# First-layer products of the first chunk of experts inside the norm before them, with attention's tail tiles and gated rows kept longer

## The chip, the cores and the metric

The kernel runs on one core of one Trainium2 chip. The metric is device time in microseconds (us) of one execution; three runs of the kernel before are given by their median. A profile is one execution recorded by the hardware. The engines are named as in its rows: PE is TensorE's matmuls and PEld its weight loads, DVE is VectorE, ACT is ScalarE, POOL is GpSimd, SP is SyncE, which issues most DMAs.

## The reference, cut to what matters

A decoder of two layers works on x of 32 batches x 56 steps x 128 features, 1792 rows in all. Each layer has three sublayers (a state-space or scan layer, an attention over a context of 32 x 1500 x 128, and a mixture of eight experts), and behind each comes x = layernorm(x + sublayer(x)). The change lies at the end of the first layer's attention and in the experts behind it:

```python
    x = _layernorm(x + _L0_attn_ref(x, ...), axis=-1)
    x = _layernorm(x + _L0_xattn_ref(ctx_1024, x, mask_BxS2_bk0, ...), axis=-1)   # ... @ W_out + b_out at its end
    x = _layernorm(x + _L0_ffn_ref(x, L0_ffn_router_w, L0_ffn_w1, L0_ffn_w2), axis=-1)
    x = _layernorm(x + _L1_attn_ref(x, ...), axis=-1)                              # the mamba layer

    # in _L0_ffn_ref, T = 1792 rows, E = 8 experts of width W = 128, TOP_K = 2
    router_logits = jnp.einsum('td,ed->te', xf, router_w)
    router_probs = jax.nn.sigmoid(router_logits.astype(jnp.float32))
    top_w, sel = jax.lax.top_k(router_probs, TOP_K)
    top_w = top_w / (top_w.sum(axis=-1, keepdims=True) + 1e-20)
    h = jnp.einsum('td,edw->etw', xf, W1e)
    a = jnp.square(jax.nn.relu(h))
    y = jnp.einsum('etw,ewd->etd', a, W2e)
    cw = jnp.zeros((T, E), dtype=x.dtype).at[jnp.arange(T)[:, None], sel].set(top_w)
    out = jnp.einsum('etd,te->td', y, cw)
```

All eight experts are computed for every row; the routing enters as the weight cw.

## The kernel before, in words

The program is written engine by engine: each stage opens a block in which every engine has its own list of instructions, and semaphores order them between engines. A block ends in a barrier of all engines, so the next block starts when the slowest engine is done. The 1792 rows are 16 tiles of 112 rows (two batches), in NC = 4 chunks of TPC = 4 tiles; a chunk seen from the feature side is CH = 448 columns.

`stage_attention` runs attention over the context and leaves `att`. Its last part is `stage_norm` with the name "bn". Over the chunks this norm does four things. TensorE turns att to features (helper `heads_to_features`, banks `ps`, ScalarE and VectorE copy them to `aT`), adds x and the output projection of attention into the banks `y` (`project`, L870), and later transposes the normalised rows (L316) and multiplies them with the router's weights (L323). VectorE computes statistics and normalises (L336 to L361). ScalarE takes the square roots (L394), copies the transposed chunk to `xT` (L408), loads the Sigmoid's table early with a small call on `warm` (L418), and at the end computes the routing probabilities of all chunks at once (L421). TensorE's loop runs over c from 0 to 6: at step c it projects chunk c, transposes chunk c - 2 and does the router product of chunk c - 3. In this call the transposed chunks and router products share the banks of `y` (narrow).

`stage_experts0` is the next block. It gives its products, squares and projections as functions to `stage_weighed`. Product n (0 to 31; chunk n // 8, expert n % 8) is one 128 x 128 by 128 x 448 fp32 multiplication (L1712), which the profile shows as two matmuls; it goes to bank n % 4 of `ph` and waits for the Relu of product n - 4. ScalarE takes a Relu of it (L1719) and squares the even units (L1722), GpSimd squares the odd ones (L1727). With LEAD = 2, TensorE does the products of chunks 0, 1 and 2, then the second-layer projections of chunk 0 (L1735), then the products of chunk 3, then the projections of chunks 1 to 3. VectorE first computes the routing weights (`route`, L1488 to L1536) from the probabilities, then weighs each projection into `z` (L1648), takes statistics, and normalises for the mamba layer behind it. SyncE loads that layer's weights in the meantime.

The four banks of `ps` and the four of `y` are all that the norm has; in the experts' stage `ph` takes four and `pj` four.

## Time and profile before

| | us |
|---|---|
| median of 3 runs (lowest, highest) | 1194.47 (1193.82, 1195.43) |
| the profiled execution's own time | 1189.86 |
| its span, first to last instruction | 1188.1 |
| mean granted TensorE clock, share of full speed | 0.914 |
| PE busy, PEld busy | 995.3 (84%), 744.6 (63%) |
| DVE, ACT, POOL busy | 965.4 (81%), 692.6 (58%), 605.3 (51%) |

The shares are averages over many stages. For this change the stretch from 674.36 (the norm's first matmul) over 695.97 (the experts' first product) to 775.24 (the mamba layer's first product) is what to look at, about 101 us of the span. A granted clock of 1.00 is 2.4 GHz, 0.50 is 1.2 GHz; a value between is a stretch with both.

### The profile page before, as it was taken

How to read it: one execution, taken by the hardware profiler on the slowest of the kernel's cores; microseconds unless marked ns; L12 is line 12 of the kernel's file. 1: busy time of each engine (PE TensorE's matmuls, PEld its weight loads, DVE VectorE, ACT ScalarE, POOL GpSimd, SP SyncE). 2: the span in 40 equal slices, each digit the busy share in tenths (PEclk: the TensorE clock that was granted, in tenths of full speed). 3: DMA queues.
4: the chain of work that ended last, by engine and by line, in shares of the span. 5: the costliest groups of instructions: out<-in, count | busy, mean ns of one | idle time of the engine just before them, and what ended most of it. 6: DMA issues, size and time to landing. Idle time of an engine off the chain costs nothing. (4 is left out here: it accounts for less than half of the span.)

```text
span 1188.1 us, 22007 instructions
## 1 busy us (share of the span) xinstructions
PE 995.3 (84%) x8207; PEld 744.6 (63%) x8207; DVE 965.4 (81%) x1835; ACT 692.6 (58%) x1474; POOL 605.3 (51%) x824
## 2 busy tenths in 40 slices
PE   8889996576799999999999899682677787878796
PEld 6555653254699999999999767531233333556655
DVE  6999999746699889889887456867899999677575
ACT  5677674054466666666665363366666566267553
POOL 5500000012797887887885332010999999425370
PEclk8699999788799999999999989887699898889989
DMA  3000000030311211111200010000200000000001
GB/s 77 2 1 1 2 1 1 1 113 8 136 45 63 78 70 66 76 70 64 77 28 1 1 25 1 1 1 0 68 1 0 1 0 1 1 1 3 2 1 31
DMA packets 18762, 33.34 MB, mean 28 GB/s; under 512 B 5200, under 2 KB 13888, under 8 KB 18656
## 3 DMA queue, kind: packets, MB, share of 16 engines
q1 hardware_dynamic: 18144, 31.89, 8.1%
q8 instruction: 65, 1.06, 0.4%
q14 instruction: 41, 0.34, 0.1%
q10 hardware_dynamic: 512, 0.05, 0.0%
HBM read 31.02 MB, written 0.92 MB: 27 GB/s over the span
## 5 line engine op out<-in xcount | busy, mean ns | idle before, releaser
L2289 POOL TENSOR_TENSOR m_h_in<-m_dtu,m_bs 128x896 f32<-128x896 f32 x64 | 131.8, 2083 | 56.8 <-ACT m_bs L2310 56.8
L817 DVE SCALAR_TENSOR_TENSOR l0r_u<-l0r_u,l0r_a_col 128x1024 f32<-128x1024 f32 x110 | 136.4, 1284 | 3.6 <-ACT l0r_u L724 3.5
L1198 POOL TENSOR_TENSOR bl_sc<-bl_sc,bl_topall 125x1456 f32<-125x1456 f32 x32 | 105.2, 3289 | 59.6 <-ACT bl_topall L1361 59.6
L2366 DVE TENSOR_TENSOR_SCAN m_hs<-msp_da,m_h_in 128x896 f32<-128x896 f32 x64 | 129.0, 2017 | 6.0 <-ACT msp_da L2328 5.4
L724 ACT ACTIVATE l0r_u<-l0r_pu 128x512 f32<-128x512 f32 x218 | 108.9, 644 | 28.1 <-PE l0r_pu L624 28.1
L624 PE MATMUL l0r_pu<-l0r_xs,l0r_eb 32*128 32x256 f32 x896 | 105.4, 446 | 6.0 <-ACT l0r_u L724 3.9
L1436 PE MATMUL bl_pS<-b_qw,bl_xcT 128*125 128x112 f32 x768 | 104.0, 278 | 0.0
L910 POOL MEMSET bq_lT<- 128x256 f32 x1 | 0.3, 312 | 189.3 <-POOLq L542 189.3
L624 PEld LDWEIGHTS l0r_pu<-l0r_xs,l0r_eb 32*128 32x128 f32 x896 | 72.4, 202 | 38.1 <-ACT l0r_u L724 28.1
L2248 PE MATMUL msp_py<-m_hc,ident 128*128 128x448 f32 x192 | 93.3, 616 | 3.2 <-DVE mg_gT L2357 3.2
L1368 ACT ACTIVATE bl_sq<-bl_pX 125x512 f32<-125x512 f32 x96 | 57.2, 596 | 62.9 <-PE bl_pX L1425 34.6
L1436 PEld LDWEIGHTS bl_pS<-b_qw,bl_xcT 128*125 128x125 f32 x768 | 91.5, 189 | 0.0
L1425 PE MATMUL bl_pX<-b_mk,bl_xcT 128*125 128x128 f32 x768 | 91.2, 276 | 0.0
L1425 PEld LDWEIGHTS bl_pX<-b_mk,bl_xcT 128*125 128x125 f32 x768 | 88.1, 191 | 0.2 <-ACT bl_xcT L1306 0.2
L1276 DVE TENSOR_REDUCE bl_top<-bl_sc 125x112 f32<-125x1456 f32 x32 | 86.3, 2696 | 1.5 <-DVE bl_sc L1256 0.5
L1256 DVE TENSOR_TENSOR bl_sc<-bl_pS,bl_inv 125x448 f32<-125x448 f32 x96 | 59.1, 620 | 27.0 <-PE bl_pS L1436 27.0
L2328 ACT ACTIVATE msp_da<-m_dt,mw_alog 128x440 f32<-128x440 f32 x128 | 75.2, 624 | 2.2 <-DVE m_hs L2366 2.0
L1290 DVE TENSOR_REDUCE bl_ss<-bl_sq 125x8 f32<-125x512 f32 x96 | 62.7, 682 | 13.9 <-ACT bl_sq L1368 9.9
L822 DVE TENSOR_SCALAR l0r_u<-l0r_u 128x1024 f32<-128x1024 f32 x112 | 72.3, 690 | 0.0
L1213 POOL TENSOR_SCALAR b_xc<-b_xc,bl_rstd,bl_shift 125x128 f32<-125x128 f32 x160 | 69.0, 448 | 1.7
L1213 POOL TENSOR_SCALAR bl_more<-bl_more,bl_rstd,bl_shift 125x128 f32<-125x128 f32 x160 | 69.0, 448 | 1.7
L1306 ACT ACTIVATE bl_xcT<-bl_pX 128x500 f32<-128x500 f32 x96 | 52.7, 584 | 19.9 <-PE bl_pX L1408 19.8
(406 smaller groups left out, 2411.5 us busy)
## 6 DMA issues: line engine op xcount, KB each, us to landing
b_xc<-in_ctx SPq DMA_DIRECT2D x16, 750.0 KB
bl_more<-in_ctx SPq DMA_DIRECT2D x16, 750.0 KB
x_tm<-in_x SPq DMA_DIRECT2D x1, 896.0 KB, 8.8
cw_cT<-in_ctx_headT SPq DMA_DIRECT2D x1, 896.0 KB, 4.6
out_dram<-x_tm SPq DMA_DIRECT2D x4, 224.0 KB, 2.5
l0r_xr<-in_x SPq DMA_DIRECT2D x4, 192.0 KB, 4.8
w_up<-in_L_ffn_w SPq DMA_DIRECT2D x1, 512.0 KB, 4.1
w_down<-in_L_ffn_w SPq DMA_DIRECT2D x1, 512.0 KB, 5.3
```

The lines of the kernel that those rows point to most:

```text
L624: last = pe.matmul(out, eb[rows, half, j0 + j, :, :], x, start=True, stop=True)
L724: act.activation(u[:, c % RC, :, :, at:at + 2 * B].rearrange("p t r x -> p (t r) x"), pu[:, n % NPU, :].rearrange("p (a x) -> p a x", x=2 ...
L817: ve.scalar_tensor_tensor(state(c, i, r), prev, a_col[:, :], state(c, i, r), ALU.mult, ALU.add).then_inc(s["step"], 1)
L1198: pool.tensor_tensor(sc[0:KP, n % 3, :, :], sc[0:KP, n % 3, :, :], over(topall[0:KP, n % 2, :].unsqueeze(1), [KP, KT + 1, QR]), ALU.subtra ...
L1213: last = pool.tensor_scalar(context(n)[:, t, :], context(n)[:, t, :], rstd[:, b, t:t + 1], shift[:, b, t:t + 1], ALU.mult, ALU.add)
L1276: ve.tensor_reduce(top[0:KP, n % 2, :], sc[0:KP, n % 3, :, :].rearrange("p k q -> p q k"), AX, ALU.max).then_inc(s["top"], 1)
L1425: last = pe.matmul(pX[0:KP, u, r * D:(r + 1) * D], xcT[:, n % 2, at], mk[:, :], start=True, stop=True)
L1436: last = pe.matmul(pS[0:KP, u, r * QR:(r + 1) * QR], xcT[:, n % 2, t * KP:(t + 1) * KP], qw[:, n, :], start=False, stop=(r == KS - 1))
L2248: last = pe.matmul(py[:, half, 0:CH], core.ident[:, :], of[:, half, :], start=(st == 0), stop=(st == DS - 1))
L2289: pool.tensor_tensor(h_in[:, n % NI, :, :], dtu[:, k % 2, :, :], both_halves(bs[:, n % NB, :]), ALU.mult).then_inc(s["db"], 1)
L2328: act.activation(da[:, n % 2, half * CH:(half + 1) * CH].rearrange("p (b t) -> p b t", t=L)[:, :, 1:L], dt[:, half, span(k)].rearrange("p ...
L2366: ve.tensor_tensor_scan(hs[:, n % NS, :, :].rearrange("p h q -> p (h q)"), da[:, n % 2, 0:H2 * CH], h_in[:, n % NI, :, :].rearrange("p h q ...
```

## The change

Four edits belong together. (1) `attention_tail` allocates aT, wout, bout and att in a scope of their own that lasts to the end of the mamba layer, and the gated rows of the first scan last as long; the norm "bn" is no longer called in `stage_attention`, but in `stage_experts0`, where the experts' tiles exist. (2) There, `ph` serves `heads_to_features` in place of its own banks, and the first eight products (EARLY = E: chunk 0) are made in the norm: TensorE makes two at each of its steps 3 to 6, behind the router product. ScalarE takes their Relus behind the copies of its own steps and squares the even units; the last two Relus and squares come behind the Sigmoid, by a new hook "last" in `stage_norm`. GpSimd gets the four odd squares in the norm's block. (3) In the experts' block the products, Relus and squares begin with unit 8. (4) The mamba scan's small buffers `bs` and `cs` are no tiles of their own but views of xT and of the mamba layer's xnT.

```diff
--- before.py
+++ after.py
@@ -419,6 +419,8 @@
                 if router is not None:
                     act.wait_ge(logits.sem, logits(NC))
                     act.activation(core.prob[:, :, :].rearrange("p (c r) e -> p c (r e)", c=NC), xt[0:T2, :, CH:CH + TPC * E], ACT.Sigmoid)
+                if beside and "last" in beside:
+                    beside["last"](act)
 
             if beside and "sync" in beside:
                 @block.sync
@@ -841,7 +843,7 @@
 LP = 64
 
 
-def stage_attention(core, gated_projection):
+def stage_attention(core, gated_projection, tail):
 
 
 
@@ -854,24 +856,30 @@
         qw = sb("qw", [D, B, QR])
         latS = sb("latS", [L, B, HB, L])
         vl = sb("vl", [P, NT, HB, VW])
-        aT = sb("aT", [HB * DH, T])
-        wout = sb("wout", [HB * DH, D])
-        bout = sb("bout", [T2, D])
+        wout, bout, att = tail.wout, tail.bout, tail.att
         negmask = sb("negmask", [P, KT, KP], BF16)
         onehot = sb("onehot", [P, B, QR], BF16)
         xc = sb("xc", [KP, NX0, KT, D])
         loads = [core.sem(f"b_load{x}") for x in range(NX)]
         stage_latents(core, gated_projection, mk, mv_ext, qw, latS, vl, wout, bout, negmask, onehot, xc, loads)
-        with scope(core, "bm") as (sb2, _):
-            att = sb2("att", [P, B, DH])
-            with scope(core, "bl") as (sb3, psum3):
-                stage_context(core, sb3, psum3, mk, mv_ext, qw, latS, vl, att, bout, negmask, onehot, xc, loads)
-            def project(pe, n, out):
-                return pe.matmul(out, aT[:, n * T2:(n + 1) * T2], wout[:, :], start=False, stop=True)
-
-            with scope(core, "bh") as (_, psum4):
-                stage_norm(core, "bn", project=project, outT=by_batch(core.xT), router=core.route0, narrow=True,
-                           beside=heads_to_features(core, psum4("ps", [P, 4, 512]), att, aT))
+        with scope(core, "bl") as (sb3, psum3):
+            stage_context(core, sb3, psum3, mk, mv_ext, qw, latS, vl, att, bout, negmask, onehot, xc, loads)
+
+
+@dataclass
+class AttentionTail:
+
+
+    aT: object
+    wout: object
+    bout: object
+    att: object
+
+
+def attention_tail(core, ctx):
+
+    sb, _ = ctx.enter_context(scope(core, "bo"))
+    return AttentionTail(aT=sb("aT", [HB * DH, T]), wout=sb("wout", [HB * DH, D]), bout=sb("bout", [T2, D]), att=sb("att", [P, B, DH]))
 
 
 def context_in(core):
@@ -1690,7 +1698,7 @@
                         next_rows(c - 1)
 
 
-def stage_experts0(core):
+def stage_experts0(core, tail):
 
     nc, d = core.nc, core.dram
     NB = 4
@@ -1705,26 +1713,72 @@
             c, e = n // E, n % E
             return c, e, hidden[:, e, c * CH:(c + 1) * CH]
 
+        EARLY = E
+
+        def product(pe, n):
+            if n >= NB:
+                pe.wait_ge(rects, n - NB + 1)
+            pe.matmul(ph[:, n % NB, 0:CH], w1[:, n % E, :], core.xT[:, n // E * CH:(n // E + 1) * CH], start=True,
+                      stop=True).then_inc(up, 1)
+
         def products(pe, c):
-            for n in range(c * E, (c + 1) * E):
-                if n >= NB:
-                    pe.wait_ge(rects, n - NB + 1)
-                pe.matmul(ph[:, n % NB, 0:CH], w1[:, n % E, :], core.xT[:, c * CH:(c + 1) * CH], start=True,
-                          stop=True).then_inc(up, 1)
+            for n in range(max(c * E, EARLY), (c + 1) * E):
+                product(pe, n)
+
+        def positive(act, n):
+            act.wait_ge(up, n + 1)
+            act.activation(unit(n)[2], ph[:, n % NB, 0:CH], ACT.Relu).then_inc(rects, 1)
+
+        def square(act, n):
+            act.wait_ge(rects, n + 1)
+            act.activation(unit(n)[2], unit(n)[2], ACT.Square).then_inc(even, 1)
 
         def squares(act):
-            for n in range(NC * E + 1):
+            for n in range(EARLY, NC * E + 1):
                 if n < NC * E:
-                    act.wait_ge(up, n + 1)
-                    act.activation(unit(n)[2], ph[:, n % NB, 0:CH], ACT.Relu).then_inc(rects, 1)
-                if n and n % 2:
-                    act.wait_ge(rects, n)
-                    act.activation(unit(n - 1)[2], unit(n - 1)[2], ACT.Square).then_inc(even, 1)
+                    positive(act, n)
+                if n % 2:
+                    square(act, n - 1)
+
+        def odd_square(pool, n):
+            pool.wait_ge(rects, n + 1)
+            pool.tensor_tensor(unit(n)[2], unit(n)[2], unit(n)[2], ALU.mult).then_inc(odd, 1)
 
         def odd_squares(pool):
-            for n in range(1, NC * E, 2):
-                pool.wait_ge(rects, n + 1)
-                pool.tensor_tensor(unit(n)[2], unit(n)[2], unit(n)[2], ALU.mult).then_inc(odd, 1)
+            for n in range(EARLY + 1, NC * E, 2):
+                odd_square(pool, n)
+
+        def attention_projection(pe, n, out):
+            return pe.matmul(out, tail.aT[:, n * T2:(n + 1) * T2], tail.wout[:, :], start=False, stop=True)
+
+        turning = heads_to_features(core, ph, tail.att, tail.aT)
+
+        def early_products(pe, c, y, kept):
+            if 3 <= c < NC + 3:
+                for n in range(2 * (c - 3), 2 * (c - 2)):
+                    product(pe, n)
+
+        def beside_roots(act, c, y):
+            turning["scalar"](act, c, y)
+            if c >= 3:
+                for n in range(2 * (c - 3), 2 * (c - 2)):
+                    positive(act, n)
+            if c >= 4:
+                square(act, 2 * (c - 4))
+
+        def behind_sigmoid(act):
+            for n in range(2 * (NC - 1), EARLY):
+                positive(act, n)
+            for n in range(2 * (NC - 2), EARLY, 2):
+                square(act, n)
+
+        def early_odd_squares(pool):
+            for n in range(1, EARLY, 2):
+                odd_square(pool, n)
+
+        stage_norm(core, "bn", project=attention_projection, outT=by_batch(core.xT), router=core.route0, narrow=True,
+                   beside={"ahead": turning["ahead"], "early": turning["early"], "vector": turning["vector"], "tensor": early_products,
+                           "scalar": beside_roots, "last": behind_sigmoid, "gpsimd": early_odd_squares})
 
         def project(pe, c, n, half, out):
             if n % TPC == 0 and half == 0:
@@ -2176,8 +2230,8 @@
         hs = sb("hs", [P, NS, H2, CH])
         hc = sb("hc", [P, NV, H2, CH])
         hcp = sb("hcp", [P, 2, H2, CH])
-        bs = sb("bs", [P, NB, CH])
-        cs = sb("cs", [P, 2, CH])
+        bs = core.xT[:, :].rearrange("p (n q) -> p n q", q=CH)
+        cs = m.xnT[:, :].rearrange("p (n q) -> p n q", q=CH)
         UNITS = NC * DS
         names = "bcopied dtu decay zeroed wideb widec db scan hc hc_pool ccopied summed summed_pool out".split()
         s = {n: core.sem(f"ms_{n}") for n in names}
@@ -2770,11 +2824,11 @@
         expert_weights(core)
         with ExitStack() as mamba:
             with lent_semaphores(core):
-                with ExitStack() as gated_scope:
-                    gated_projection = stage_scan(core, gated_scope)
-                    stage_attention(core, gated_projection)
+                gated_projection = stage_scan(core, mamba)
+                tail = attention_tail(core, mamba)
+                stage_attention(core, gated_projection, tail)
                 mamba_weights(core, mamba)
-                stage_experts0(core)
+                stage_experts0(core, tail)
             with ExitStack() as causal:
                 causal_weights(core, causal)
                 with ExitStack() as gated_scope:
```

TensorE from the norm's second transposed chunk to the experts' first projections, before. bn_y are the norm's banks, f_ph the products' banks, f0r_pj the projections'; L297 is the end of the norm's block:

```order
L316 MATMUL bn_y<-ident,x_tm 128x112 x4
L323 MATMUL bn_y<-w_route,xT 112x8 x4
L316 MATMUL bn_y<-ident,x_tm 128x112 x4
L323 MATMUL bn_y<-w_route,xT 112x8 x4
L316 MATMUL bn_y<-ident,x_tm 128x112 x4
L323 MATMUL bn_y<-w_route,xT 112x8 x8
L297 UNCONDITIONAL_BRANCH
L1595 UNCONDITIONAL_BRANCH
L1712 MATMUL f_ph<-xT,w_up 128x448 x24
L1735 MATMUL f0r_pj<-w_down,f_hidden 112x128 x32
L1712 MATMUL f_ph<-xT,w_up 128x448 x8
```

The same place in the change:

```order
L323 MATMUL bn_y<-w_route,xT 112x8 x4
L1721 MATMUL f_ph<-xT,w_up 128x448 x2
L316 MATMUL bn_y<-ident,x_tm 128x112 x4
L323 MATMUL bn_y<-w_route,xT 112x8 x4
L1721 MATMUL f_ph<-xT,w_up 128x448 x2
L323 MATMUL bn_y<-w_route,xT 112x8 x4
L1721 MATMUL f_ph<-xT,w_up 128x448 x2
L297 UNCONDITIONAL_BRANCH
L1603 UNCONDITIONAL_BRANCH
L1721 MATMUL f_ph<-xT,w_up 128x448 x16
L1789 MATMUL f0r_pj<-w_down,f_hidden 112x128 x32
L1721 MATMUL f_ph<-xT,w_up 128x448 x8
```

The row of 24 products behind the block's end is 16 now; the other eight stand in pairs behind the router products (L323), of which the first pair stands just ahead of the rows shown.

ScalarE from the last square root of the norm to the experts' first Relus, before. xT is the transposed chunk, w_prob the routing probabilities, f_hidden the experts' hidden units:

```order
L394 ACTIVATE bn_std<-bn_mv,eps_ln 112x4
L408 ACTIVATE xT<-bn_y 128x448
L418 ACT_TABLE_LOAD
L418 ACTIVATE bn_warm<-eps_ln 112x1
L408 ACTIVATE xT<-bn_y 128x448 x2
L421 ACTIVATE w_prob<-bn_y 112x128
L297 UNCONDITIONAL_BRANCH
L1613 UNCONDITIONAL_BRANCH
L1719 ACTIVATE f_hidden<-f_ph 128x448 x2
L1722 ACTIVATE f_hidden<-f_hidden 128x448
```

The same place in the change, up to the end of the norm's block:

```order
L1730 ACTIVATE f_hidden<-f_ph 128x448 x2
L418 ACT_TABLE_LOAD
L418 ACTIVATE bn_warm<-eps_ln 112x1
L408 ACTIVATE xT<-bn_y 128x448
L1730 ACTIVATE f_hidden<-f_ph 128x448 x2
L1734 ACTIVATE f_hidden<-f_hidden 128x448
L408 ACTIVATE xT<-bn_y 128x448
L1730 ACTIVATE f_hidden<-f_ph 128x448 x2
L1734 ACTIVATE f_hidden<-f_hidden 128x448
L421 ACTIVATE w_prob<-bn_y 112x128
L1730 ACTIVATE f_hidden<-f_ph 128x448 x2
L1734 ACTIVATE f_hidden<-f_hidden 128x448 x2
```

Two Relus (L1730) now stand ahead of the table load, two Relus and a square (L1734) ahead of the last copy and again ahead of the Sigmoid (L421), and two Relus and two squares follow it.

GpSimd across the two blocks in the change (before, the first of these rows was not there and the last was x16):

```order
L1745 TENSOR_TENSOR f_hidden<-f_hidden 128x448 x4
L297 UNCONDITIONAL_BRANCH
L1591 UNCONDITIONAL_BRANCH
L1593 MEMSET f0r_earlier 112x64
L1596 AFFINE_SELECT f0r_earlier<-f0r_earlier 112x64
L1599 MEMSET mw_wbc 128x256
L1600 MEMSET mw_bcb 128x1
L1745 TENSOR_TENSOR f_hidden<-f_hidden 128x448 x12
```

The four odd squares of chunk 0 stand in front of the norm's end now.

## Rows read from the trace of the kernel before

**Rows 1.** Busy time by stretch: us, PE, PEld, DVE, ACT, POOL (instructions), PEclk, DMA

```profile
674.36:687.95 13.59, 12.80 (x112) 12.12 (x112) 9.35 (x47) 6.72 (x19) 0.00 (x0) 1.00 0.01 2
687.95:695.93 7.98, 6.04 (x33) 5.89 (x32) 2.81 (x9) 3.52 (x7) 0.00 (x1) 0.58 0.01 2
695.93:699.42 3.49, 3.45 (x5) 1.85 (x6) 2.97 (x4) 0.64 (x2) 0.78 (x4) 0.50 0.38 56
699.42:715.79 16.37, 16.37 (x44) 8.16 (x44) 6.47 (x9) 15.62 (x33) 10.25 (x11) 1.00 0.16 32
715.79:730.95 15.16, 14.59 (x91) 11.19 (x90) 7.79 (x28) 6.89 (x15) 4.24 (x6) 1.00 0.00 1
730.95:775.24 44.29, 28.27 (x200) 25.56 (x199) 36.61 (x156) 11.70 (x30) 0.68 (x1) 0.84 0.00 1
...
688.00:689.00 1.00, 0.01 (x1) 0.00 (x0) 1.00 (x4) 0.98 (x3) 0.00 (x0) 1.00 0.00 0
689.00:690.00 1.00, 0.62 (x4) 0.63 (x5) 0.96 (x4) 0.99 (x2) 0.00 (x0) 0.59 0.00 0
```

**Rows 2.** TensorE's timeline: start, us, engine, line, operation, [idle before <- releaser]

```profile
686.70 0.60 PE L316 MATMUL bn_y<-ident,x_tm 112*128 112x112 f32 x4 [0.32 <-DVE x_tm L361]
687.14 0.86 PE L323 MATMUL bn_y<-w_route,xT 128*112 128x8 f32 x8
689.38 1.01 PE L316 MATMUL bn_y<-ident,x_tm 112*128 112x112 f32 x4 [1.37 <-DVE x_tm L361]
690.18 1.53 PE L323 MATMUL bn_y<-w_route,xT 128*112 128x8 f32 x8
691.56 0.99 PE L316 MATMUL bn_y<-ident,x_tm 112*128 112x112 f32 x4
692.34 3.02 PE L323 MATMUL bn_y<-w_route,xT 128*112 128x8 f32 x16
695.97 19.99 PE L1712 MATMUL f_ph<-xT,w_up 128*128 128x448 f32 x48 [0.61 <-PEq L297]
715.79 4.53 PE L1735 MATMUL f0r_pj<-w_down,f_hidden 128*112 128x128 f32 x40
...
723.86 6.18 PE L1712 MATMUL f_ph<-xT,w_up 128*128 128x448 f32 x16
```

**Rows 3.** ScalarE's timeline over the norm's end and the stage's start

```profile
685.42 0.53 ACT L408 ACTIVATE xT<-bn_y 128x448 f32<-128x448 f32 x1
...
688.10 0.52 ACT L408 ACTIVATE xT<-bn_y 128x448 f32<-128x448 f32 x1
688.63 1.28 ACT L418 ACT_TABLE_LOAD   x1
689.93 0.20 ACT L418 ACTIVATE bn_warm<-eps_ln 112x1 f32<-112x1 f32 x1
690.42 0.54 ACT L408 ACTIVATE xT<-bn_y 128x448 f32<-128x448 f32 x1 [0.29 <-PE bn_y L316]
692.58 0.54 ACT L408 ACTIVATE xT<-bn_y 128x448 f32<-128x448 f32 x1 [1.62 <-PE bn_y L316]
695.39 0.28 ACT L421 ACTIVATE w_prob<-bn_y 112x128 f32<-112x128 f32 x1 [2.27 <-PE bn_y L323]
697.83 0.54 ACT L1719 ACTIVATE f_hidden<-f_ph 128x448 f32<-128x448 f32 x1 [2.16 <-PE f_ph L1712]
...
699.77 0.57 ACT L1722 ACTIVATE f_hidden<-f_hidden 128x448 f32<-128x448 f32 x1
```

**Rows 4.** VectorE's timeline: the norm's end, the routing's end, two weighings

```profile
689.44 1.36 DVE L361 TENSOR_SCALAR x_tm<-bn_y,bn_mv,bn_rstd 112x128 f32<-112x128 f32 x4
...
705.87 0.29 DVE L1536 TENSOR_TENSOR f0r_used<-f0r_used,f0r_total 112x128 f32<-112x128 f32 x1
716.96 0.35 DVE L1648 SCALAR_TENSOR_TENSOR f0r_z<-f0r_pj,f0r_used,x_tm 112x128 f32<-112x128 f32 x1 [10.79 <-PE f0r_pj L1735]
...
730.95 0.35 DVE L1648 SCALAR_TENSOR_TENSOR f0r_z<-f0r_pj,f0r_used,x_tm 112x128 f32<-112x128 f32 x1 [5.92 <-PE f0r_pj L1735]
```

**Rows 5.** GpSimd's timeline: the first odd square

```profile
699.96 0.93 POOL L1727 TENSOR_TENSOR f_hidden<-f_hidden 128x448 f32<-128x448 f32 x1 [3.11 <-ACT f_hidden L1719]
```

## The prediction

> **What bounds the kernel now.** I read the busy time and granted clock by stretch first, then the timeline of each engine over the norm's end and the stage behind it. The reader is to see five things. First, the norm's end is bound by TensorE at its lower clock. Up to 687.95 TensorE is busy 12.80 of 13.59 us at clock 1.00; then it waits 1.37 us for VectorE, the clock is 1.00 in 688 to 689 and 0.59 in 689 to 690, and the remaining transposes and router products (689.38 to 692.34 + 3.02 = 695.36) run at 0.50, the 1.2 GHz level [rows 1, 2]. VectorE is done with the norm by 689.44 + 1.36 = 690.80 [rows 4], so nothing but TensorE and the ScalarE copies sets the end; the norm's last operation, the Sigmoid, ends at 695.39 + 0.28 = 695.67 [rows 3].
>
> Second, the experts' stage opens with 24 first-layer products, 48 matmuls, from 695.97 to the first projection at 715.79, and TensorE is busy all of it (3.45 of 3.49 us, then 16.37 of 16.37) [rows 1, 2]. Third, a product is two matmuls: at clock 1.00 44 matmuls take 16.37 us, 0.372 each, so 0.75 us a product; in the first 3.49 us at 0.50 five matmuls take 0.70 to 0.75 each, so 1.5 a product [rows 1]. Fourth, VectorE stands for 10.79 us before its first weighing at 716.96: its routing was done at 705.87 + 0.29 = 706.16, and it waits for TensorE [rows 4]. So the stage is bound by the count of products in front of the first projection. Fifth, VectorE's later 5.92 us wait at 730.95 is for the last eight products (6.18 us), which the change leaves where they are [rows 2, 4]; whatever the first projection gains, all behind it gains too, as the two engines only hand to each other.
>
> **The change part by part.** *Moved products, first two.* Products 0 and 1 come behind the router product of chunk 0, which ends at 687.14 + 0.86 = 688.0 [rows 2]. Their chunk of xT was copied by 685.42 + 0.53 [rows 3]. They run 688.0 to 689.5 at 0.75 each; the next transposes began at 689.38, so these two cost 0.1 us: the wait for VectorE hides them.
>
> *Products 2 to 5.* These stand in line on TensorE and delay the router by their length, unless the clock changes. At the upper clock a chunk's transposes take 0.44 (686.70 to 687.14) and a chunk's router product 0.86 [rows 2]. From 689.5 the queue then is 0.44 + 0.86 + 1.5 + 0.44 + 0.86 + 1.5 + 0.86 = 6.46, so the last router product ends at 695.96, against 695.36 before: +0.6. In other words four products add 3.0 and the first two 0.1, and running the rest at the upper clock takes back 2.5 (5.98 before, 3.46 now). That the clock holds is my choice: what it fell after was 1.37 us of idle behind short router products [rows 1, 2], and that gap is now full of the very matmuls during which it rose from 0.50 to 1.00 at 699.42 [rows 1].
>
> The Trainium skill, "TensorE: Matmul & The Clock Gate", Part 1, has it that the slow level is the default and that activity releases it; the rise at 699.42 agrees, and by that rule the clock holds here too. The same page, Part 4, says transposes don't count as activity, which speaks for a fall all the same; no row here separates transposes, and the price of a fall is the second and third rival below.
>
> *ScalarE's order.* Each pair of Relus stands ahead of work that TensorE needs. Relu 1 can start 0.36 after product 1 (product 0 at the lower clock: 695.97 + 1.5 to 697.83 [rows 2, 3]), so 689.86 to 690.4; then the table load (1.28) and its warm-up (0.2), which nothing waited for before; then the copy of chunk 2, 691.9 to 692.4 [rows 3]. TensorE wants that copy at 692.7: 0.3 spare. The copy of chunk 3 comes behind Relus 2 and 3 and one square (0.54, 0.54, 0.57) and ends at 694.6, wanted at 695.1: 0.5 spare. I cost both at nothing; lost cover would cost a few tenths. The number of table loads doesn't change.
>
> *The tail.* Product 5 ends at 695.1, its Relu at 696.0, a square at 696.6, the Sigmoid at 696.85. Products 6 and 7 end at 695.96 + 1.5 = 697.46, Relu 7 at 697.46 + 0.36 + 0.54 = 698.36, and two squares (1.14) at 699.5; GpSimd's fourth odd square (0.93, [rows 5]) ends at 699.4 beside them. The norm ends at 699.5 instead of 695.67: +3.8. None of this tail is covered; it ends in the block's barrier.
>
> *The stage behind it.* It starts at 695.97 + 3.8 = 699.77 with 16 products, 12.0 us at the upper clock. TensorE has then idled 2.3 us, longer than the 1.37 that the fall came after, so a fall is likely, but some of the slow time passes in the idle itself. Bounds: nothing, or what the lower clock cost before, 5 matmuls at 0.375 more = 1.87 [rows 1]. I take the middle, 0.94. First projection: 699.77 + 12.94 = 712.7 against 715.79: -3.1; with the bounds -4.0 and -2.2. VectorE's routing moves with the block: it ends 10.2 us after the block's first product (695.97 to 706.16), now at 710.0, and the first weighing, 1.17 behind the projection, at 713.9: 3.9 us of the cover are left.
>
> *Edits with one answer, nothing.* Attention's tail tiles and the gated rows only live longer; the rows bs and cs lie in xT and xnT, with as many buffers in use and the same waits. The loads of the next layer's weights start 3.8 later and are wanted only at the norm behind the weighing, tens of us on. GpSimd squares beside VectorE only from 690.4 on, when the norm's VectorE work is all but over.
>
> **Sum.** Norm +3.8, stage's opening 19.82 to 12.94 = -6.9, together -3.1. Against the profiled execution's own 1189.86 (span 1188.1) that is 1186.8. The median of the timed runs, 1194.47, lies 4.6 above that execution; the same step gives 1191.4.
>
> **The rivals.** *The clock never falls*, neither in the norm nor in the idle tail: -4.0, 1190.5. For it: more matmuls throughout. Against it: 2.3 us of idle.
>
> *The clock falls at about 689.4 as before and comes back on the way.* The rise took 3.45 us of dense products before [rows 1]; here they are mixed with transposes and router products. Some 5 us at half rate cost 2.5 of work: the -4.0 or -3.1 shrinks to about -1: 1193.5. For it: the same transposes and router products are there. Against it: the two products fill the gap.
>
> *The clock falls and stays low until the stage's products have run* (slower). From 689.5: transposes and router product 2.18, products 3.0, then 2.3, 3.0, and 1.51 for the last router product, to 701.5; products 6 and 7 to 704.5; Relu and squares (2.0) to 706.5; restart at 706.8, 10.9 late; 16 products 12.0 + 1.87: first projection at 720.7, +4.9, so 1199.4. Place: the end of the norm. It decides once TensorE spends more than about 8 us of that path at the lower clock, as half of each is lost and -4.0 is there to lose. For it: four of the six blocks there are not products. Against it: products would be over half of the time at either clock.
>
> *The change only moves work* because VectorE's routing becomes the bound: that needs 3.9 us more in the routing, and none of its operations changes: no gain below that, and I give it with everything unforeseen the last few per cent.
>
> **How the numbers follow.** Forecast with its bounds and the first rival (-2.2 to -4.0): 62%. Clock back on the way: 24%. Clock low throughout: 9%. Others: 5%. About 0.2%, 2.4 us, is what a measurement of this kernel can tell from no change. Of the forecast's share some seven eighths lie beyond 2.4, with a little from the second rival: faster 55%. Same 34%: the rest of these two. Slower 11%: the third rival and part of the others. The likeliest case alone spans 1190.3 to 1192.5. The range reaches from a full gain with 1.5 for the scatter of the medians (1189.0) to a little above no change (1195.6), which leaves out the slow clock.
>
> **What would show it.** Right: in the norm's end four pairs of first-layer products, the first pair between 688 and 689.5; clock near 1.00 from 689 to 696; the Sigmoid near 696.8; 32 instead of 48 matmuls before the first projection, which comes some 13 us after the block's start; VectorE's wait before its first weighing near 3.9 instead of 10.79. Wrong: 0.50 in the norm's end, product matmuls at 0.75 there; a ScalarE copy on which TensorE waits; or a first projection that is no earlier.

## The result, and the profile after

The changed kernel takes 0.9953 of the time before, 95% interval 0.9934 to 0.9972: 1189.65 us median of 8 runs against 1194.14 of 8. (The ratio is that of the runs; the two medians alone differ by 4.5 us and give 0.9962.) It is faster, and by more than forecast: the forecast 1191.4 is 0.9974 of 1194.47, just outside the interval, and 0.9953 of 1194.47 is 1188.9, just under the range's lower end of 1189.0. Two later sets of runs gave 0.9928 (0.9902 to 0.9953) and 0.9945 (0.9924 to 0.9966). The prediction was wrong in size, and one of its steps failed; the section on it says which.

The profiled execution has a span of 1188.6 us, 0.5 longer than that of before, although the kernel is faster. The first scan, whose code is the same, ended 7.5 us later in it: the next norm's first matmul starts at 243.5 instead of 236.0. Over the profiles of this study that start lies between 236.0 and 244.2, whatever the kernel, so a whole span says little here; differences of starts from the norm "bn" on say more. From the norm's first matmul of x to the end the profiles took 511.6 us before and 504.4 in the change, 7.2 less, where the three ratios stand for 5.6, 8.6 and 6.6 us. This is busy time by stretch, the stretches cut at the same places of the program as in [rows 1] (us, PE, PEld, DVE, ACT, POOL, clock, DMA):

```profile
682.05:695.65 13.60, 12.84 (x113) 12.17 (x114) 9.39 (x48) 6.74 (x19) 0.00 (x0) 1.00 0.01 3
695.65:706.85 11.20, 9.30 (x49) 5.80 (x48) 2.78 (x9) 9.14 (x19) 3.73 (x4) 1.00 0.00 0
706.85:720.84 13.99, 13.80 (x33) 6.90 (x34) 9.57 (x12) 10.54 (x22) 7.29 (x11) 0.88 0.27 51
720.84:735.99 15.15, 14.58 (x91) 11.19 (x90) 7.79 (x28) 6.89 (x15) 4.23 (x6) 1.00 0.00 1
735.99:777.78 41.79, 25.63 (x200) 22.51 (x199) 36.61 (x156) 11.71 (x30) 0.68 (x1) 0.93 0.00 1
```

Against [rows 1]: the norm's end took 7.98 us at clock 0.58 and takes 11.20 at 1.00; the opening took 3.49 + 16.37 and takes 13.99; and the last stretch, in which the change does nothing and every engine has as many instructions as before, took 44.29 at 0.84 and takes 41.79 at 0.93. TensorE's timeline shows the first two (L316 and L323 as before, L1721 the products, L1789 the projections):

```profile
694.80 0.86 PE L323 MATMUL bn_y<-w_route,xT 128*112 128x8 f32 x8
695.52 1.75 PE L1721 MATMUL f_ph<-xT,w_up 128*128 128x448 f32 x4
697.10 0.55 PE L316 MATMUL bn_y<-ident,x_tm 112*128 112x112 f32 x4
697.49 0.86 PE L323 MATMUL bn_y<-w_route,xT 128*112 128x8 f32 x8
...
702.49 0.86 PE L323 MATMUL bn_y<-w_route,xT 128*112 128x8 f32 x8
703.20 1.75 PE L1721 MATMUL f_ph<-xT,w_up 128*128 128x448 f32 x4
707.04 13.96 PE L1721 MATMUL f_ph<-xT,w_up 128*128 128x448 f32 x32 [2.09 <-PEq L297]
720.84 4.53 PE L1789 MATMUL f0r_pj<-w_down,f_hidden 128*112 128x128 f32 x40
```

From the first of these rows to the end of the products in the norm TensorE has no idle time: a pair of products takes about 1.5 us, a chunk's transposes and router product 1.1. Then it stands 2.09 us in the tail. ScalarE and GpSimd in the same place:

```profile
697.87 1.28 ACT L418 ACT_TABLE_LOAD   x1
...
699.27 0.53 ACT L408 ACTIVATE xT<-bn_y 128x448 f32<-128x448 f32 x1
...
701.01 0.55 ACT L408 ACTIVATE xT<-bn_y 128x448 f32<-128x448 f32 x1
...
703.59 0.27 ACT L421 ACTIVATE w_prob<-bn_y 112x128 f32<-112x128 f32 x1
...
705.43 1.03 ACT L1734 ACTIVATE f_hidden<-f_hidden 128x448 f32<-128x448 f32 x2
```

```profile
705.61 0.93 POOL L1745 TENSOR_TENSOR f_hidden<-f_hidden 128x448 f32<-128x448 f32 x1 [1.37 <-ACT f_hidden L1730]
```

The norm's last operations are the odd square (to 706.54) and the two even ones (to 706.46), 2.7 us behind the Sigmoid's end; before, the Sigmoid was the last [rows 3]. VectorE's two ends of its wait, to be held against 10.79 us in [rows 4]:

```profile
716.93 0.29 DVE L1544 TENSOR_TENSOR f0r_used<-f0r_used,f0r_total 112x128 f32<-112x128 f32 x1
722.00 0.35 DVE L1656 SCALAR_TENSOR_TENSOR f0r_z<-f0r_pj,f0r_used,x_tm 112x128 f32<-112x128 f32 x1 [4.78 <-PE f0r_pj L1789]
```

The surprise is behind that. TensorE's projections in the weighing, before (L1735; 2.70 is its wait for VectorE in the last column):

```profile
740.79 4.07 PE L1735 MATMUL f0r_pj<-w_down,f_hidden 128*112 128x128 f32 x32 [0.19 <-DVE f0r_z L1648]
747.56 5.23 PE L1735 MATMUL f0r_pj<-w_down,f_hidden 128*112 128x128 f32 x32 [2.70 <-DVE f0r_z L1648]
753.29 4.07 PE L1735 MATMUL f0r_pj<-w_down,f_hidden 128*112 128x128 f32 x32 [0.51 <-DVE f0r_z L1648]
760.06 4.54 PE L1735 MATMUL f0r_pj<-w_down,f_hidden 128*112 128x128 f32 x24 [2.70 <-DVE f0r_z L1648]
```

and in the change:

```profile
752.60 4.07 PE L1789 MATMUL f0r_pj<-w_down,f_hidden 128*112 128x128 f32 x32 [2.70 <-DVE f0r_z L1656]
756.85 4.07 PE L1789 MATMUL f0r_pj<-w_down,f_hidden 128*112 128x128 f32 x32 [0.18 <-DVE f0r_z L1656]
763.62 3.19 PE L1789 MATMUL f0r_pj<-w_down,f_hidden 128*112 128x128 f32 x24 [2.70 <-DVE f0r_z L1656]
```

The same two waits of 2.70 us stand at the same places of the program. Before, the projections behind each of them run slowly (5.23 in place of 4.07, 4.54 in place of 3.19); in the change they don't. The stretch from chunk 0's statistics to chunk 3's, before and then in the change:

```profile
733.10:767.30 34.20, 24.55 (x176) 22.73 (x176) 31.21 (x132) 6.45 (x16) 0.00 (x0) 0.90 0.00 1
```

```profile
738.20:769.90 31.70, 21.91 (x176) 19.68 (x176) 31.24 (x132) 6.45 (x16) 0.00 (x0) 1.00 0.00 1
```

As many instructions, the same VectorE time; clock 0.90 and 1.00; 2.5 us. All that lies behind the first projection, before and then in the change:

```profile
715.79:1188.10 472.31, 354.94 (x2499) 212.59 (x2497) 377.22 (x629) 258.76 (x491) 250.18 (x137) 0.88 0.03 7
```

```profile
720.84:1188.60 467.76, 349.72 (x2499) 208.14 (x2497) 376.82 (x629) 259.02 (x491) 250.51 (x137) 0.89 0.03 7
```

The same 2499 matmuls keep TensorE busy 5.2 us less, the other engines' times differ by 0.4 at most, and the stretch is 4.5 us shorter.

### The profile page after: what moved, and what is told of

It is laid out like the page before. It is cut to its first block and busy times, and to the rows that moved or that the text cites. A ratio compares the mean times of both kernels' runs of the same rounds, so it can differ in the third digit from the quotient of the medians.

```text
span 1188.6 us, 22008 instructions
## 1 busy us (share of the span) xinstructions
PE 997.4 (84%) x8207; PEld 743.7 (63%) x8207; DVE 965.4 (81%) x1835; ACT 693.8 (58%) x1474; POOL 605.2 (51%) x824
## 5 line engine op out<-in xcount | busy, mean ns | idle before, releaser
L2343 POOL TENSOR_TENSOR m_h_in<-m_dtu,xT 128x896 f32<-128x896 f32 x64 | 132.1, 2087 | 57.1 <-ACT xT L2364 57.0
L626 PE MATMUL l0r_pu<-l0r_xs,l0r_eb 32*128 32x256 f32 x896 | 110.0, 476 | 6.0 <-ACT l0r_u L726 3.8
L626 PEld LDWEIGHTS l0r_pu<-l0r_xs,l0r_eb 32*128 32x128 f32 x896 | 76.7, 217 | 38.4 <-ACT l0r_u L726 26.9
```

The lines of the kernel that those rows point to most:

```text
L626: last = pe.matmul(out, eb[rows, half, j0 + j, :, :], x, start=True, stop=True)
L2343: pool.tensor_tensor(h_in[:, n % NI, :, :], dtu[:, k % 2, :, :], both_halves(bs[:, n % NB, :]), ALU.mult).then_inc(s["db"], 1)
```

## The experiments

The times of all profiles, in us, worked out as differences between first starts and good to 0.1, are in one table: N from the norm's first matmul of x to the next block's first GpSimd operation; O from there to the first projection; W from chunk 0's statistics to chunk 3's in the weighing; M from the mamba layer's first product to its first readout product; S from there to the next attention's values (the mamba scan); and R from the norm's first matmul of x to the end of the span.

| kernel | N | O | W | M | S | R |
|---|---|---|---|---|---|---|
| before | 19.4 | 19.9 | 34.2 | 68.2 | 221.5 | 511.6 |
| before_again | 19.4 | 19.9 | 34.2 | 68.2 | 221.6 | 511.7 |
| room_only | 19.4 | 20.0 | 34.2 | 68.2 | 221.6 | 511.9 |
| late2 | 20.2 | 20.9 | 33.0 | 67.6 | 220.4 | 510.6 |
| late4 | 21.1 | 20.5 | 33.7 | 67.1 | 219.7 | 510.7 |
| warm_gap_only | 17.4 | 20.9 | 33.0 | 67.6 | 220.4 | 507.8 |
| warm_weigh_only | 19.0 | 20.9 | 31.7 | 66.6 | 219.4 | 506.1 |
| all_behind_router | 28.9 | 14.0 | 34.2 | 68.1 | 221.5 | 515.1 |
| the change (after) | 22.7 | 14.0 | 31.7 | 67.4 | 220.3 | 504.4 |
| after_again | 22.7 | 12.3 | 31.7 | 67.4 | 220.2 | 502.6 |
| after_third | 22.7 | 14.0 | 31.7 | 67.4 | 220.3 | 504.5 |
| warm_tail | 22.7 | 12.3 | 33.0 | 67.5 | 220.4 | 504.3 |
| no_tail | 21.4 | 12.3 | 33.7 | 67.0 | 219.6 | 503.3 |
| no_tail_warm_weigh | 21.1 | 12.3 | 31.7 | 67.3 | 220.2 | 501.2 |

Four theories were held against each other. A: the gain is made up to the first projection, by filling TensorE and keeping its clock up. B: the longer lives and shared tiles bring part of it. C: the faster stages behind are the luck of single executions. D: the stages behind take a time that depends on the moment at which they start.

**The change without its early products (room_only), and both kernels once more.** In room_only EARLY is 0 and the hooks for ScalarE's end and GpSimd are left away:

```diff
-        EARLY = E
+        EARLY = 0
```

> The change without its early products: attention's tail tiles and the gated rows live on, the norm is called in the experts' stage and shares its banks, bs and cs lie in xT and xnT, but all 24 products stand in the experts' block again. Theory A (the gain is made between the norm's first matmul and the first projection, by TensorE filled and kept at its upper clock): no gain, time within 2.4 us of before; that stretch 41.4 us as before (38.8 in the change), TensorE again at 0.50 in the norm's end. Theory B (the longer lives and the shared tiles bring part of the gain in the stages behind): 1.5 to 2.5 us faster than before, with the stretch at 41.4 and the mamba scan's stage shorter in the profile. Theory C (the 2.5 us that the change's profile shows between first projection and the mamba layer's first product is the place where the clock happened to fall in the one execution of before): that stretch, 59.5 us before and 57.0 in the change, lies anywhere from 57 to 59.5 in this profile, whatever the edits.

> The change as it is, profiled and timed once more. Theory A: norm's first matmul to first projection 38.8 us within 0.5 (24.99 for the norm, 13.8 or, where the clock does not fall in the tail, down to 12.0 for the opening); total 2.5 to 3.5 us below before. Theory B: total 4 to 5 us below before. Theory C: the stretch from first projection to the mamba layer's first product is not 57.0 every time but up to 59.5, with the 2.7 us waits of TensorE followed by matmuls at half rate in the longer ones.

> The kernel before, profiled and timed once more, as a measure of what one execution differs from another. Theory C: norm's first matmul to first projection 41.4 us within 0.5, but first projection to the mamba layer's first product anywhere from 57 to 59.5 by whether the clock falls in TensorE's 2.7 us waits, and the first scan (up to 236 us in before's profile, 243.5 in the change's, with the same code) differing by some us as well. Theory B: 59.5 again in the second stretch. Total: no difference from before beyond its interval.

room_only: 0.9996 (0.9975 to 1.0017), and every column of its row is that of before to 0.3 us. Theory B falls: lives, banks and shared tiles cost and bring nothing that can be measured. before_again: 1.0000 (0.9981 to 1.0019), with W 34.2 again, and after_again and after_third have W 31.7 again. after_third, for which R of 502 to 505 and a total 5 to 8 us below before were expected, came at 504.5 and, by its ratio of 0.9945, 6.6 below. Theory C falls as I had put it: from the norm on, these executions of one kernel repeat to 0.1 or 0.2 us in W, M and S, and the difference between the kernels is not luck. What does differ between executions is the first scan, and in a few of them more: in after_again the attention in front of the norm (370.8 us in place of 372.2) and the opening, where the clock did not fall in the tail. The two of before met none of this, but two profiles below, no_tail and warm_weigh_only, have 374.0 us for that attention, whose code is the same in all. That opening in after_again:

```profile
703.90:716.20 12.30, 12.12 (x33) 6.19 (x34) 9.38 (x12) 10.53 (x22) 8.69 (x11) 1.00 0.31 58
```

The prediction's bounds of 12.0 and 13.87 were both met within 0.3 us, its middle in no execution.

**A delay (late2, late4).** room_only with extra ScalarE copies behind the Sigmoid, two or four of them:

```diff
+        def late(act):
+            for i in range(2):
+                act.activation(unit(NC * E - 1 - i)[2][0:T2], core.x_tm[:, :, :].rearrange('p n d -> p (n d)')[:, 0:CH], ACT.Copy)
...
-                           "scalar": beside_roots})
+                           "scalar": beside_roots, "last": late})
```

> The kernel without early products (as room_only), with two extra ScalarE copies behind the Sigmoid into hidden units that are written again later: nothing but a delay of about 1.0 us in front of the experts' block. Theory D (the 2.5 us that the change gains between the first projection and the last statistics, and 2 us in the mamba layer, come from when these stages start and not from what the change does in them): that stretch, 50.3 us in three executions without early products and 47.9 in two with them, is not 50.3 here; it may be 47.9 or between, and the total may fall although work was added. Rival E (the stages behind gain from something that the early products change in them, such as less work waiting): 50.3 and 1.0 us slower.

> The same with four extra copies, a delay of about 1.9 us. Theory D: first projection to last statistics again by the moment of the start, between 47.9 and 50.3 and not the same as with two copies in every stage behind. Rival E: 50.3 and 1.9 us slower.

late2 took 0.9989 (0.9975 to 1.0003), late4 0.9997 (0.9978 to 1.0015): by time alone neither is told from before. The profiles tell: N grew by 0.8 and 1.7 and O by 1.0 and 0.6, yet R fell by about 1 us in both, as W, M and S all fell. In late2 the projections behind the second 2.70 us wait ran fast, and those behind the first slowed down only later (48 matmuls in 7.35 us, where 32 take 4.07):

```profile
753.60 7.35 PE L1793 MATMUL f0r_pj<-w_down,f_hidden 128*112 128x128 f32 x48 [2.70 <-DVE f0r_z L1656]
761.27 2.00 PE L1793 MATMUL f0r_pj<-w_down,f_hidden 128*112 128x128 f32 x16 [0.31 <-DVE f0r_z L1656]
765.97 3.19 PE L1793 MATMUL f0r_pj<-w_down,f_hidden 128*112 128x128 f32 x24 [2.70 <-DVE f0r_z L1656]
```

Theory D stands and rival E falls: work that does nothing but start the later stages at another moment shortens them, in late2 by 1.2 (W), 0.6 (M) and 1.1 (S) us.

**The weighing's waits filled (warm_weigh_only).** The kernel before, with a filler ahead of TensorE's two long waits:

```diff
+                        filler(pe, m)
                         if m >= 4:
                             pe.wait_ge(s["weighed"], place((m - 4) // HALVES, (m - 4) % HALVES, EH - 1) + 1)
...
+        def filler(pe, m):
+            if m in (21, 29):
+                pe.wait_ge(rects, NC * E)
+                for i in range(2):
+                    pe.matmul(ph[:, i, 0:CH], w1[:, i, :], core.xT[:, 0:CH], start=True, stop=True)
```

> The kernel before, with two products made for nothing in each of TensorE's two 2.7 us waits in the weighing of the projections (ahead of projections 21 and 29 of 0 to 31). Theory D (the 2.5 us between first projection and last statistics are projections at half rate behind these two waits): first weighing to last statistics of chunk 3 31.7 + 16.2 us as in the change, in place of 34.2 + 16.2, with the opening and the norm as before; total 2 to 3 us less, apart from what the mamba layer's start makes of it. Rival (the stretch is shorter in the change because less work waits there): 34.2.

0.9974 (0.9956 to 0.9991), and W is 31.7. The waits are filled and the projections behind them run at the upper clock:

```profile
752.17 1.67 PE L1743 MATMUL f_ph<-xT,w_up 128*128 128x448 f32 x4
755.04 4.07 PE L1736 MATMUL f0r_pj<-w_down,f_hidden 128*112 128x128 f32 x32 [1.20 <-DVE f0r_z L1649]
759.29 4.07 PE L1736 MATMUL f0r_pj<-w_down,f_hidden 128*112 128x128 f32 x32 [0.19 <-DVE f0r_z L1649]
763.20 1.67 PE L1743 MATMUL f_ph<-xT,w_up 128*128 128x448 f32 x4
766.06 3.19 PE L1736 MATMUL f0r_pj<-w_down,f_hidden 128*112 128x128 f32 x24 [1.19 <-DVE f0r_z L1649]
```

So the weighing is 2.5 us shorter with TensorE's clock kept through two waits, by products made for nothing and without any early product. How much of that is the filler's, this one profile doesn't separate, because its execution differs from before's ahead of the weighing already. The code is that of before up to there, and yet the attention took 374.0 us, the gap in the norm was not followed by half rate at once, and the opening took 20.9:

```profile
696.48 0.60 PE L316 MATMUL bn_y<-ident,x_tm 112*128 112x112 f32 x4 [1.38 <-DVE x_tm L361]
696.92 0.86 PE L323 MATMUL bn_y<-w_route,xT 128*112 128x8 f32 x8
```

late2 and warm_gap_only, whose openings also took 20.9, have W 33.0 with no filler in the weighing, half rate behind the second wait and full rate behind the other. Held against them the filler is worth 1.3 us, against before 2.5. (M and S also fell, by 1.6 and 2.1, for which only the start moved.)

**The norm's gap filled (warm_gap_only).** The kernel before, with two of chunk 0's products made once more in the 1.37 us gap, into banks that nobody reads any more:

```diff
+                def filler(pe, c, y, kept):
+                    if c == 3:
+                        for n in range(2):
+                            pe.matmul(spare[:, n, 0:CH], core.up[:, n, :], core.xT[:, 0:CH], start=True, stop=True)
...
-                           beside=heads_to_features(core, psum4("ps", [P, 4, 512]), att, aT))
+                           beside=dict(heads_to_features(core, spare, att, aT), tensor=filler))
```

> The kernel before with two first-layer products of chunk 0 made once more, for nothing, into banks that nobody reads any more, behind the router product of chunk 0, where TensorE idles 1.37 us; all 24 products still stand in the experts' block. Theory A (the wait filled keeps the clock at its upper level in the norm's end): norm's first matmul of x to the Sigmoid's start 16.4 us in place of 18.9, clock 1.00 there; the opening 19.9 as before; total 2.5 us less, apart from the stages behind. Rival (the clock falls in the norm's end by its transposes and router products all the same): 18.9 or 19.0. Theory D (the stages behind take a time that depends on the moment at which they start, since the clock falls in some of TensorE's waits and not in others): first projection to the norm's last statistics 31.7 us or 34.2 or between, not fixed at the 50.3 of before (16.1 + 34.2).

0.9959 (0.9945 to 0.9974). The norm's end after the gap, with the filler in it (L878):

```profile
696.15 1.75 PE L878 MATMUL bh_ps<-xT,w_up 128*128 128x448 f32 x4
697.74 0.55 PE L316 MATMUL bn_y<-ident,x_tm 112*128 112x112 f32 x4
698.12 0.86 PE L323 MATMUL bn_y<-w_route,xT 128*112 128x8 f32 x8
...
699.60 2.01 PE L323 MATMUL bn_y<-w_route,xT 128*112 128x8 f32 x16
702.22 21.02 PE L1719 MATMUL f_ph<-xT,w_up 128*128 128x448 f32 x48 [0.61 <-PEq L297]
```

The router product of chunk 1 takes 0.86 in place of 1.53 in [rows 2], the last two 2.01 in place of 3.02: N fell by 2.0, where 2.5 was expected, since the clock fell during the last router products, a few us later than before. Half of that was lost again at once: the opening took 20.9 in place of 19.9, as more of the low level now lay in it. The clock in the norm's end is thus worth 2.0 alone and about 1.0 together with what it does to the opening, and filling the gap does keep it up there. (The attention took 372.2 us in this profile, as in before's.)

**All eight products behind the router (all_behind_router).** The same work as in the change, not interleaved; ScalarE's Relus and squares of it come behind the Sigmoid:

```diff
         def early_products(pe, c, y, kept):
-            if 3 <= c < NC + 3:
-                for n in range(2 * (c - 3), 2 * (c - 2)):
+            if c == NC + 2:
+                for n in range(EARLY):
                     product(pe, n)
```

> The change with all eight early products behind the last router product and their Relus and squares behind the Sigmoid, in place of pairs between. Theory A: the clock falls in the norm's end as before, so the Sigmoid starts 18.9 us behind the norm's first matmul of x (19.4 in the change); products 7.9 us, five matmuls at half rate, and a tail of about 2 us make the next block start at 28.9 (22.7 in the change); with 12.0 to 13.9 us of opening the first projection is at 41 to 43, against 39.3 before and 36.6 in the change: 1.5 to 3.5 us slower than before, apart from the stages behind. Rival (the place does not matter, only that eight products have left the opening): as the change, 36 to 37.

1.0020 (1.0003 to 1.0037): slower than before. TensorE's rows repeat the gap and the half rate of [rows 2], then the eight products:

```profile
693.38 1.01 PE L316 MATMUL bn_y<-ident,x_tm 112*128 112x112 f32 x4 [1.37 <-DVE x_tm L361]
...
696.34 3.02 PE L323 MATMUL bn_y<-w_route,xT 128*112 128x8 f32 x16
699.21 8.31 PE L1721 MATMUL f_ph<-xT,w_up 128*128 128x448 f32 x16
709.61 13.96 PE L1721 MATMUL f_ph<-xT,w_up 128*128 128x448 f32 x32 [2.09 <-PEq L297]
```

N + O is 42.9 against 39.3 before and 36.7 in the change, the upper part of what was expected. To take eight products out of the opening is worth nothing by itself; the interleaving, which fills the gap and keeps the clock, is worth 6.2.

**The tail filled (warm_tail), and the tail taken out (no_tail).** warm_tail is the change with two products made for nothing behind product 7, in TensorE's idle. In no_tail Relus 6 and 7 and the last odd square move into the experts' block, and GpSimd squares units 4 and 6 there:

```diff
-            for n in range(1, EARLY, 2):
+            for n in range(1, EARLY - 2, 2):
                 odd_square(pool, n)
...
-            for n in range(EARLY + 1, NC * E, 2):
+            for n in (4, 6, EARLY - 1, *range(EARLY + 1, NC * E, 2)):
                 odd_square(pool, n)
```

> The change, with two first-layer products made once more behind product 7, into banks 0 and 1 after Relus 4 and 5, for nothing: TensorE's idle of 2.1 us in the norm's tail shrinks to about 0.6 us; the block's end is not moved. Theory A (the opening's 13.9 us in one execution of the change is the clock that falls in that idle, 12.3 where it does not): 12.0 to 12.3 in every execution; next block's start unchanged at 22.7 us behind the norm's first matmul of x. Rival (the fall has another cause): 13.9 in this profile.

> The change with what follows the Sigmoid in the norm taken out: Relus 6 and 7 and the last odd square stand in the experts' block, where GpSimd also takes squares 4 and 6. Theory A: the norm ends with product 7, 1.7 us earlier (23.3 us from its first matmul to the next block's first product in place of 24.99); TensorE's idle in front of the block shrinks from 2.09 to about 0.5 us, so the clock holds and the opening's 16 products take 12.0 to 12.4 in place of 13.8; together about 3.3 us less than the change in that stretch (35.5 in place of 38.8), and 3 us in the total. Rival (the tail is hidden anyway, since the routing on VectorE sets the first weighing): TensorE earlier, but the first weighing no earlier than 5 us after the routing's end allows; total within 1 us of the change. Second rival: ScalarE, which is as full as TensorE in the opening, falls behind by the two Relus and hands 1.1 us back.

The opening in warm_tail, and then in no_tail:

```profile
702.36 1.67 PE L1763 MATMUL f_ph<-xT,w_up 128*128 128x448 f32 x4
704.62 12.27 PE L1721 MATMUL f_ph<-xT,w_up 128*128 128x448 f32 x32 [0.59 <-PEq L297]
```

```profile
702.66 1.75 PE L1721 MATMUL f_ph<-xT,w_up 128*128 128x448 f32 x4
704.89 12.27 PE L1721 MATMUL f_ph<-xT,w_up 128*128 128x448 f32 x32 [0.47 <-PEq L297]
```

With idle of 0.59 or 0.47 us in place of 2.09, 16 products take 12.27 in place of 13.96: the prediction's bound of 12.0 plus 0.3. But the total of warm_tail is 0.9949 (0.9932 to 0.9966), that of the change on the same chip 0.9945: no gain, and R is 504.3, as in the change. The 1.7 us gained in the opening stand in N + O and are gone by the end, 1.3 of them in W (33.0 in place of 31.7). That fits theory D, but the loss does not follow from the shorter opening: after_again has the same N and O and kept W at 31.7. What differs between these two is in front of the norm, where after_again's attention took 370.8 us and warm_tail's 372.2. no_tail took 0.9915 (0.9894 to 0.9936) against 0.9928 of the change on its chip, not told apart by time; N + O is 33.7, 3.0 under the change (3.3 were expected), and W gave 2.0 back in this profile, one of the two with 374.0 us of attention.

**Tail out and weighing filled (no_tail_warm_weigh).** Both edits together.

> The change without its tail (as no_tail), with the two fillers in the weighing. In no_tail's profile the weighing's second part took 33.8. Theory D: 31.7 here, so 2.1 us less than no_tail between first weighing and last statistics; total about 1185 or less and below the change. Rival: 33.8 and no difference from no_tail.

W is 31.7 again, as expected, but it is not shown that the filler did it: the attention took 372.2 here and 374.0 in no_tail, so the two weighings did not start at the same moment, and the change has W 31.7 with no filler. R is 501.2, the shortest of all, 3.3 under after_third, and these 3.3 us stand in N + O, so they are the tail's. By time it took 0.9926 (0.9904 to 0.9947) against 0.9945 (0.9924 to 0.9966) of after_third on the same chip: the better median, 1186.35 against 1187.66, but the intervals overlap, so that it beats the change rests on one trace and is not shown by its time.

## Why the prediction was wrong

- *Moved products in the norm: right.* The first pair filled the gap, the clock stayed at 1.00, ScalarE's copies and its table load held nobody up (no idle of TensorE ahead of L316 or L323), and the norm grew by 3.3 in N where 3.8 was forecast. The Sigmoid came 0.5 later where 1.2 was forecast, mainly since ScalarE took up product 5's Relu at 702.69, 0.04 us behind the product's end at 702.65, and not 0.36.
- *The tail: right in kind.* 2.7 us behind the Sigmoid, uncovered.
- *The opening: at its bounds, and the middle was no value.* 14.0, 12.3 and 14.0 in three executions; 12.0 and 13.87 were the ends, 12.94 was forecast. It is either one or the other.
- *VectorE's routing: right*, with 4.78 us of wait left, 3.9 forecast.
- *Up to the first projection:* -2.6, -4.3 and -2.6 in N + O; forecast -3.1, and -4.0 for the rival in which the clock never falls, which is what after_again shows. That -2.6 lies near -3.1 is in part luck: the norm grew by 0.5 less than forecast, and the opening came out 1.0 above the forecast middle.
- *The step that failed:* "whatever the first projection gains, all behind it gains too". The stages behind were taken as a shift without a term of their own. They have one: from the first projection to the end 472.3 us before (1188.1 - 715.8) and 467.8 in the change (1188.6 - 720.8), -4.5, of which, to 0.1, 2.5 in the weighing and 2.1 in the mamba layer (M 0.8, S 1.3). It repeated in all three profiles of the change (467.8, 467.7, 467.9) and in neither of before. For the weighing the cause is shown, by its timeline, the delays and the fillers: the clock in waits that the program had all along. For M and S it is argued, from TensorE's shorter busy time for as many matmuls and from the granted clock. Summed over the records of the granted clock, TensorE was at the lower level for 109.8 us between the first projection and the end before and for 99.2 in the change, and all 14 profiles fall into three groups: 99.1 to 99.3 us at that level with the stretch 466.2 to 467.9 long, 102.5 to 103.1 with 469.1 to 469.6, and 109.8 to 109.9 with 472.2 to 472.5. The range, whose lower end allowed 1.5 us for scatter only, left this term out.

The Trainium skill, "TensorE: Matmul & The Clock Gate", Part 1, has activity release the slow level. The fillers agree in the plainest way: results that nobody reads keep TensorE at the upper level (12.27 us against 13.96 for 16 products, 0.86 against 1.53 for a router product). That the same page of the Trainium skill calls the place of the change variable from run to run fits the first scan, where 54.6 us at the lower level went with 236.0 us and 92.2 with 244.2, and the opening; it fits the stages behind less, which repeated to 0.2 us in the profiles of one kernel.

What stays open: why before's stages behind were at the slow end of what D allows (34.2, while other starts gave 31.7 to 33.7), and which starts give which; the runs show only that it depends on the moment, and not on N and O alone, as after_again and warm_tail show. In M and S no filler was tried. Nor is it shown that before's stages behind always come out slow: warm_weigh_only, with the same code up to the weighing, reached it with another norm and opening.

## What to carry to other kernels

A move of TensorE work pays by the waits it fills and by the clock that it keeps in the work behind them, not by the stage it leaves: up to the first projection, the same eight products gained 2.6 us interleaved and lost 3.6 in one piece. Where TensorE waits again and again, here 1.4 to 2.7 us at a time, the stages behind a change can have a term of their own, here of the size of the gain itself; bound it by reading how much of them runs at each clock, and don't judge a change in front of them by one total. Two spare products in such a wait show whether the clock falls there; what that is worth needs executions that reach the wait at the same moment.

## What the runs showed of the hardware that was not expected

A wait of 2.70 us of TensorE was followed by half rate or not, by the moment at which it came: never in the weighing of the change's three profiles, always in the three profiles of before and room_only, and in between with delays of 1 or 2 us. Work added in front shortened the whole: late2, 0.8 us more in N, 1.0 us less in R. And from the norm on the profiles of one kernel repeated its stages to 0.2 us, but for the change's opening (12.3 or 14.0), while its first scan differed by up to 8 us between executions; the exception is warm_weigh_only, which left that pattern before its edit came into play.
